# Residual kept in DRAM, normalisations of the combination on ScalarE, and expert weights copied as 16-bit words, in a graph convolution and mixture-of-experts kernel

**Profile.** One profiled execution on the slowest core, in us unless ns is written; L12 is line 12 of the kernel. 1 busy time (PEld: TensorE's weight loads), 2 busy tenths in 40 slices (PEclk: granted clock), 3 DMA queues, 4 the chain that ended last, 5 costly groups with the idle time before them and its releaser, 6 DMA issues.

```text
span 592.2 us, 13199 instructions
## 1 busy us (share of the span) xinstructions
PE 467.4 (79%) x3793; PEld 447.0 (75%) x3793; DVE 443.2 (75%) x1816; ACT 342.9 (58%) x986; POOL 385.1 (65%) x364
## 2 busy tenths in 40 slices
PE   0487898999999977987949779999998998988000
PEld 0476898989998877977848779999988887878000
DVE  2554796989898989888766665554598988989664
ACT  1122436464554524344435356777899999999643
POOL 1865565555454466677777777777777777377770
PEclk9988999999999989999868699999999999999655
DMA  8597877787868681416935346666666667575321
GB/s 197 180 285 253 302 221 261 242 275 237 281 214 303 213 289 69 154 52 226 304 107 153 110 122 183 185 182 181 186 163 187 180 177 189 139 189 138 102 67 44
DMA packets 124117, 111.66 MB, mean 189 GB/s; under 512 B 8048, under 2 KB 110736, under 8 KB 123920
## 3 DMA queue, kind: packets, MB, share of 16 engines
q1 hardware_dynamic: 114112, 93.34, 50.8%
q0 software_dynamic: 8192, 16.79, 10.3%
q10 hardware_dynamic: 1744, 0.69, 0.8%
HBM read 65.18 MB, written 37.75 MB: 174 GB/s over the span
## 4 chain that ended last, share of the span: by engine, by line
PE 30%; DVE 27%; ACT 17%; issue 12%; POOL 6%; DMA 6%; DVEq 0%; SPq 0%; POOLq 0%; ACTq 0%
PE AG L665 9%; PE AG L504 7%; ACT hid L893 6%; PE AG L682 5%; POOL gath L447 4%; ACT gath L866 4%; DVE vv L1024 4%; DMA adj_st<-in_adj 3%; DVE st L967 3%; DMA xhat<-in_x 2%; PE TR L651 2%; DVE sm L1015 2%; PE GP L682 2%; DVE topi L1083 2%; ACT xn L743 2%
## 5 line engine op out<-in xcount | busy, mean ns | idle before, releaser
L447 POOL DMA_INDIRECT gath<-expert_outputs,pos x128 | 131.2, 1025 | 46.2 <-issue 45.9
L437 POOL DMA_INDIRECT expert_inputs<-xhat,pos x128 | 125.9, 983 | 41.1 <-issue 37.7
L665 PE MATMUL AG<-pack,hid 128*128 x768 | 125.2, 287 | 13.1 <-DVE ysb L1303 6.2
L665 PEld LDWEIGHTS AG<-pack,hid 128*128 128x128 f32 x768 | 104.0, 197 | 21.8 <-issue 21.2
L504 PE MATMUL AG<-zp,mask_even 128*128 128x258 f32 (+1 forms) x512 | 79.7, 300 | 10.4 <-DVE vv L1024 8.9
L504 PE MATMUL AG<-zp,mask_odd 128*128 128x258 f32 (+1 forms) x512 | 79.7, 299 | 8.4 <-DVE vv L1024 5.1
L1303 DVE TENSOR_TENSOR ysb<-AG,pack 128x128 f32<-128x128 f32 x192 | 54.5, 284 | 37.6 <-PE AG L665 37.2
L781 ACT ACTIVATE ee<-vv,neg 128x256 f32<-128x256 f32 x64 | 32.6, 509 | 84.0 <-DVE vv L1024 83.2
L893 ACT ACTIVATE hid<-AG,wc 128x128 f32<-128x128 f32 x216 | 66.3, 370 | 23.2 <-PE AG L682 22.9
L414 POOL TENSOR_SCALAR mask_even<-adj_st 128x1024 fp32r<-128x1024 int32 x16 | 48.1, 3007 | 45.1 <-DMA adj_st<-in_adj 33.5
L504 PEld LDWEIGHTS AG<-zp,mask_even 128*128 128x128 f32 x512 | 67.8, 197 | 12.6 <-issue 11.2
(11 more groups left out here) (145 smaller groups left out, 964.9 us busy)
## 6 DMA issues: line engine op xcount, KB each, us to landing
adj_st<-in_adj SPq DMA_DIRECT2D x32, 1024.0 KB, 6.1
expert_inputs<-zero SPq DMA_DIRECT2D x48, 256.0 KB, 8.0
xs<-expert_inputs SPq DMA_DIRECT2D x48, 256.0 KB
expert_outputs<-ysb SPq DMA_DIRECT2D x48, 256.0 KB
xhat<-in_x SPq DMA_DIRECT2D x8, 512.0 KB, 7.5
xhat<-xn SPq DMA_DIRECT2D x8, 512.0 KB, 3.4
out<-h SPq DMA_DIRECT2D x16, 256.0 KB, 2.3
xb<-xhat SPq DMA_DIRECT2D x7, 512.0 KB, 3.5
```

The lines of the kernel that those rows point to most:

```text
L437: pool.indirect_dma_start(xs_d[g][:, :], bass.IndirectOffsetOnAxis(ap=pos[:, b, k, t:t + 1], axis=0), xhat2[:, b * T + t, :], None).then_i ...
L447: pool.indirect_dma_start(gath[c % 4][:, t * KSEL + k, :], None, y_d[g][:, :], bass.IndirectOffsetOnAxis(ap=pos[:, n // T, k, n % T:n % T ...
L665: m = nc.tensor.matmul(YB[r % 2][:, 0:H], hid[:, r % 4, half, :], pack[:, bass.ds(e, 1), W2C + half * H:W2C + (half + 1) * H] .rearrange(" ...
```

**Starting point.**

- median of 3 runs: 595.51 us (594.45 to 597.09)
- profiled execution, its own time: 593.95 us
- its span: 592.2 us
- mean granted TensorE clock: 0.929
- TensorE, VectorE, ScalarE, GpSimd busy: 79%, 75%, 58%, 65% of the span
- chain that ended last: TensorE, VectorE, ScalarE, issue, GpSimd, DMA: 30%, 27%, 17%, 12%, 6%, 6%

**Computes.**

```python
# masks: adj == 1, and (adj == 1) & (adj != 1), which is empty; deg = max(sum of the mask, 1)
def conv(x, w_rel, w_root, b):
    out = jnp.einsum('bnd,de->bne', x, w_root) + b
    for r in range(R):
        agg = jnp.einsum('bij,bid->bjd', masks[r], x) / deg[r]
        out = out + jnp.einsum('bjd,de->bje', agg, w_rel[r])
    return out
# graph layer: h = elu(conv(elu(conv(layernorm(x)))))
x = x + _L0_gnn_ref(_layernorm(x), ...)

def _L0_ffn_ref(x, ...):
    gate_logits = x @ gate_w + gate_b
    topk_vals, topk_idx = jax.lax.top_k(gate_logits, 2)
    topk_w = jax.nn.softmax(topk_vals, axis=-1)
    h = jax.nn.relu(jnp.einsum('bsh,ehf->bsef', x, w1) + b1)
    expert_out = jnp.einsum('bsef,efh->bseh', h, w2) + b2
    sel = jnp.take_along_axis(expert_out, topk_idx[:, :, :, None], axis=2)
    moe = jnp.sum(topk_w[..., None] * sel, axis=2)
    y = x + moe
    return layernorm(y) * gamma + beta
x = x + _L0_ffn_ref(_layernorm(x), ...)
```

**Modification.**

- The residual x1b of each batch is stored to DRAM in the convolution phase (keep_x1) and loaded by quads (x1_load) into one of two buffers; mean2, std2 and ScalarE's recomputation of the residual go. VectorE's second elu waits until the store of the batch before has landed, and the store of batch 6 comes ahead of the loads of the expert weights in the queue.
- ScalarE normalises all four tiles of a quad (two before); VectorE none (two before).
- TensorE and VectorE load the expert numbers of 16 tiles at once, every second round.
- The copy of 258 float32 words of weights is written as one of 516 int16 words.
- The last part of a quad's combination runs in the first tile of the next round.

```diff
--- before.py
+++ after.py
@@ -49,6 +49,7 @@
     x_v = x_d.rearrange("b (t p) d -> p (b t) d", p=P)
     out_v = out_d.rearrange("b (t p) d -> p (b t) d", p=P)
     adj_v = adj_d.rearrange("b (i p) j -> b p i j", p=P)
+    x1_d = nc.dram_tensor("residual", (P, NT, H), f32).ap()
     SLOTS = [n * OCT * P for n in NO]
     xs_d = [nc.dram_tensor(f"expert_inputs_{g}", (SLOTS[g], H), f32).ap() for g in range(NG)]
     y_d = [nc.dram_tensor(f"expert_outputs_{g}", (SLOTS[g], H), f32).ap() for g in range(NG)]
@@ -66,8 +67,6 @@
 
 
         xhat2 = sb("xhat2", [P, NT, H])
-        mean2 = sb("mean2", [P, NT])
-        std2 = sb("std2", [P, NT])
         gates = sb("gates", [P, NT, KSEL])
         pos = sb("pos", [P, NB, KSEL, T], i32)
         EPAD = 2
@@ -165,7 +164,7 @@
         rc1 = sb("rc1", [P, QT])
         nmc = sb("nmc", [P, QT])
         yc = xh1[:, 0:QT, :]
-        uc = xh1[:, QT:2 * QT, :]
+        uc = [xh1[:, QT:2 * QT, :], xb[:, 0:QT, :]]
         oc = h1[:, :, :].rearrange("p (u t) d -> p u t d", u=2)
 
 
@@ -203,6 +202,8 @@
         dve_rstd = sem("dve_rstd")
         pool_xh1, act_xh2 = sem("pool_xh1"), sem("act_xh2")
         xh2_kept = sem("xh2_kept")
+        x1_kept = sem("x1_kept")
+        x1_in = [sem(f"x1_in{u}") for u in range(2)]
         pe_gate, dve_m1, pe_rank, dve_rank = sem("pe_gate"), sem("dve_m1"), sem("pe_rank"), sem("dve_rank")
         dve_carry = sem("dve_carry")
         pe_cnt, dve_cnt, dve_pos = sem("pe_cnt"), sem("dve_cnt"), sem("dve_pos")
@@ -216,7 +217,7 @@
         passed, passed_pool = sem("passed"), sem("passed_pool")
         dve_gath = sem("dve_gath")
         dve_varc, act_lnc, act_rsc = sem("dve_varc"), sem("act_lnc"), sem("act_rsc")
-        dve_rstdc, act_x1c, act_nc = sem("dve_rstdc"), sem("act_x1c"), sem("act_nc")
+        dve_rstdc, act_nc = sem("dve_rstdc"), sem("act_nc")
         act_gated = sem("act_gated")
 
         def wait(eng, s, v):
@@ -255,7 +256,6 @@
         block = ctx.enter_context(nc.Block())
 
         LAG = 2
-        ACT_NORMS = 2
         AHEAD = 3
         N_SMALL = 11
         N_DCONST = 10
@@ -284,6 +284,18 @@
                 sp.dma_start(xhat2[:, bass.ds(b * T, T), :].rearrange("p t d -> p (t d)"),
                              xn2[:].rearrange("p t d -> p (t d)")).then_inc(xh2_kept, 16)
 
+            def keep_x1(b):
+
+                sp.wait_ge(dve_h, pair_no(1, b + 1, PAIRS - 1) + 1)
+                sp.dma_start(x1_d[:, b * T:(b + 1) * T, :], x1b[:]).then_inc(x1_kept, 16)
+
+            def x1_load(c):
+
+                wait(sp, dve_out, c - 1)
+                if c < 2:
+                    sp.wait_ge(x1_kept, 16 * NB)
+                sp.dma_start(uc[c % 2], x1_d[:, c * QT:(c + 1) * QT, :]).then_inc(x1_in[c % 2], 16)
+
             def clear(pieces):
 
                 for g, z in pieces:
@@ -294,6 +306,8 @@
 
                 load_x(b)
                 copy_x(b)
+                if b > 2:
+                    keep_x1(b - 3)
                 for p in range(2):
                     adj_load(b, p)
                 clear(pieces)
@@ -322,10 +336,12 @@
             per = -(-len(pieces) // (NB - 1))
             for b in range(1, NB):
                 step_loads(b, pieces[(b - 1) * per:b * per])
+            keep_x1(NB - 3)
             keep(NB - 3)
             sp.wait_ge(pe_ag, pair_no(1, NB - 1, PAIRS))
             sp.wait_ge(dve_mask, NB * PAIRS)
             sp.wait_ge(pool_mask, NB * PAIRS)
+            keep_x1(NB - 2)
             sp.dma_start(pack[:, :, 0:F], w1_d.rearrange("e h f -> h e f")).then_inc(pack_in, 16)
             w2_v = w2_d.rearrange("e (c p) h -> c p e h", p=P)
             for c in range(FH):
@@ -363,6 +379,7 @@
                     xs_load(2 * o + 4, g4, 0)
                 if u is not None:
                     out_store(o - C0, u)
+                    x1_load(o - C0 + 2)
                 y_store(2 * o + 1, g, 1)
 
             def arrived(g):
@@ -373,9 +390,13 @@
             for q in range(3):
                 xs_load(q, 0, q % 2)
             keep(NB - 1)
+            keep_x1(NB - 1)
             for g in range(NG):
                 start, end = O0[g], O0[g + 1] - 2
                 for o in range(start, end):
+                    if o == C0 - 2:
+                        x1_load(0)
+                        x1_load(1)
                     oct_io(o, g, o % 2 if o >= C0 else None)
                 if g + 1 < NG:
                     arrived(g + 1)
@@ -383,6 +404,8 @@
                     oct_io(end + u, g, u if end >= C0 else None, following=(g + u, g + 1))
             for c in range(CT, CQ):
                 out_store(c, c % 2)
+                if c + 2 < CQ:
+                    x1_load(c + 2)
             for u in range(2):
                 sp.wait_ge(o_out[u], 16 * CQ // 2)
                 sp.wait_ge(y_out[u], 16 * O0[NG])
@@ -653,8 +676,9 @@
 
             def experts_before(s):
 
+                n = 2 * OCT if s < O0[NG] * OCT else LAG
                 return nc.values_load_multi_w_load_instructions(
-                    emap[0:1, bass.ds(s, OCT)], engines=(mybir.EngineType.PE,), min_val=0, max_val=E - 1,
+                    emap[0:1, bass.ds(s, n)], engines=(mybir.EngineType.PE,), min_val=0, max_val=E - 1,
                     skip_runtime_bounds_check_because="place_tiles() clamps them to 0..E-1")[1]
 
             def down(s, r, e):
@@ -668,8 +692,10 @@
                                          start=(half == 0), stop=(half == FH - 1))
                 m.then_inc(pe_y, 1)
 
-            def oct(o, first=False, last=False, early=False, tight=False):
-                ex = experts_before(o * OCT)
+            def oct(o, last=False, early=False, tight=False):
+                if o % 2 == 0:
+                    before[:] = experts_before(o * OCT)
+                ex = before[o % 2 * OCT:]
                 for r in range(OCT):
                     u, t = r // QT, r % QT
                     if t == 0:
@@ -683,7 +709,7 @@
                                              wc[:, r, half * P:(half + 1) * P],
                                              xsT[:, u, t * P:(t + 1) * P], start=True, stop=True)
                     m.then_inc(pe_up, 1)
-                    if not (first and r < LAG):
+                    if s >= LAG:
                         down(s - LAG, (r - LAG) % OCT, ex[r])
                     if early:
                         routing(s)
@@ -698,8 +724,9 @@
             pe.wait_ge(dve_v, 2 * NB * PAIRS)
             pe.wait_ge(pack_in, 16 * (2 + FH))
             pe.wait_ge(dve_tiles, 1)
+            before = []
             for o in range(EARLY):
-                oct(o, first=o == 0, early=True)
+                oct(o, early=True)
             pe.wait_ge(dve_tiles, NG)
             pe.wait_ge(dve_cnt, NG)
             oct(EARLY, tight=True)
@@ -868,17 +895,12 @@
 
             def combine(c):
 
-                wait(act, dve_out, c)
+                rsqrt(mvc[:, :, 1], dve_varc, c + 1, lnc[:], rc0[:], act_lnc, act_rsc)
+
+            def combine_norm(c):
+
+                act.wait_ge(dve_rstdc, c + 1)
                 for t in range(QT):
-                    nc.scalar.activation(uc[:, t, :], xhat2[:, bass.ds(c * QT + t, 1), :].rearrange("p o d -> p (o d)"),
-                                         ACT.Identity, scale=std2[:, bass.ds(c * QT + t, 1)],
-                                         bias=mean2[:, bass.ds(c * QT + t, 1)]).then_inc(act_x1c, 1)
-                rsqrt(mvc[:, :, 1], dve_varc, c + 1, lnc[:], rc0[:], act_lnc, act_rsc)
-
-            def combine_norm(c):
-
-                act.wait_ge(dve_rstdc, c + 1)
-                for t in range(ACT_NORMS):
                     m = nc.scalar.activation(yc[:, t, :], yc[:, t, :], ACT.Identity, scale=rc0[:, t:t + 1],
                                              bias=nmc[:, t:t + 1])
                 m.then_inc(act_nc, 1)
@@ -1039,6 +1061,7 @@
                 dve.wait_ge(act_e, pair_no(1, i, p) + 1)
                 n = link(V.scalar_tensor_tensor(mm_[:, r], ee[:, r, :, :], 1.0, vv[:, r, :, :], ALU.min, ALU.max))
                 wait(dve, act_xh2, (i - 1) * T)
+                wait(dve, x1_kept, (i - 1) * 16)
                 me.wait(n)
                 V.scalar_tensor_tensor(x1b[:, 2 * p:2 * p + 2, :], mm_[:, r], -1.0,
                                        xhat2[:, bass.ds((i - 1) * T + 2 * p, 2), :], ALU.add, ALU.add)\
@@ -1047,12 +1070,6 @@
             def stats2(i, p):
                 dve.wait_ge(dve_h, pair_no(1, i, p) + 1)
                 ln_stats(1, lambda t: x1b[:, t, :], (2 * p, 2 * p + 1))
-
-            def keep_stats(b):
-
-                link(V.scalar_tensor_tensor(std2[:, bass.ds(b * T, T)], mv[:, 1, :, 1], EPS, rstd[:, 1],
-                                            ALU.add, ALU.mult))
-                link(V.tensor_copy(mean2[:, bass.ds(b * T, T)], mv[:, 1, :, 0]))
 
             def make_mask(b, p, parity):
 
@@ -1194,8 +1211,6 @@
                         convolved(0, i, p, parity, lambda: elu1(i, p - 1))
```

(57 more changed lines are left out.)

**After the run.** Run time went up by 1.4%.

The changed kernel takes 600.91 us (median of 4, 600.39 to 602.81) against 594.98 us for the kernel before beside it. The ratio is 1.0145 (95% interval 1.0097 to 1.0194): slower. The profiled execution has a span of 601.1 us, 8.9 us more than the 592.2 us of before.

The account below looks back on a forecast made before the run. GpSimd's gathers were taken to set the end and ScalarE to bind the combining rounds; -4.5 (rounds), -2 (convolution), -0.5 (register loads) and +0.7 (tail) gave about -6.3 us, so 589.2 us, range 583 to 598 us.

Parts of the forecast that it names:

- GpSimd's gathers set the end: End of kernel: GpSimd issues 128 indirect gathers from 401 us, about 1.3 us apart, running to 578 us.
- the rounds before 514 us count through the hole in them: Rounds 12 to 19: work saved there counts until GpSimd's 7.2 us wait is closed; 6 us at most, 4.5 counted.
- later rounds count nothing: Expert rounds after GpSimd's wait ends at 514 us: savings there were taken to add nothing.
- ScalarE binds the rounds: Rounds carrying the combination: ScalarE was taken as the limit, 29.9 of 30 us busy, against VectorE's 27.0.
- 1.52 us off: Combining rounds: four residual activations a quad leave ScalarE, 1.52 us in the chain.
- 0.76 us on: Combining rounds: two normalisations added to ScalarE, about 0.76 us at the same rate.
- save 0.76 us a round: Combining rounds: ScalarE's net saving, 0.76 us of a 10.2 us round.
- loading the expert numbers for two rounds at once brings 0.5 us: Register loads in the expert rounds: one load for two rounds was claimed to save 0.5 us.
- the 16-bit copy takes the same time as the 32-bit one: VectorE's weight copy: twice the elements, each expected twice as fast, so unchanged time.
- A slower 16-bit copy: VectorE's weight copy keeps the 32-bit rate per element: +0.14 us a tile, or +0.4; about 606 us; slower overall given 0.16.
- the two small operations a batch in the convolution phase are worth 2 us: Convolution phase, VectorE on the chain: two small operations a batch go, 2.7 us in all, 2 counted.
- The tail, +0.7 us for four normalisations in a row: After the last gather: two more normalisations on ScalarE in place of a parallel pair, costing 0.7 us.

**Why the prediction was wrong.**

The prediction was 589.2 us from a kernel at 595.5 us, faster; the kernel takes 600.9 us against 595.0 us, ratio 1.0145. The main cause: two more normalisations of a quad on ScalarE lie on a loop between ScalarE and VectorE that sets the length of a round, and the ScalarE work that was taken away did not lie on it. Done alone in the kernel before, the move of the normalisations took eight rounds from 81.6 to 87.0 us (86.5 with the whole change) and the time to a ratio of 1.0086; with two of the four normalisations back on VectorE, the changed kernel went from a ratio of 1.0145 to 1.0058. That is about 5 us either way. The change as a whole has a ratio 0.006 above that of the moved normalisations alone, at equal rounds; the intervals (1.0097 to 1.0194 and 1.0052 to 1.0120) just overlap, and what this part is, if it is one, is open.

**That GpSimd's gathers set the end, and that the rounds before 514 us count through the hole in them: right.** The hole is GpSimd's wait for the third group's expert outputs: the last store of that group was sent at 510.1 us before and at 515.2 after, and the hole ends 4.2 and 4.1 us later. Its end moved from 514.3 to 519.3 us, by as much as the eight rounds ahead of it lengthened (4.9 us), and the end of the kernel with it; that is 5.0 of the 8.9 us between the two profiled executions. That later rounds count nothing: wrong. It would hold only if the last group's outputs were in DRAM before GpSimd came to them. In the changed kernel their store was sent at 559.2 us (549.7 before) and took 4.2 us to land, to 563.4; GpSimd was ready at 562.7 us, and two new holes cost 2.7 us. The first, 1.1 us beyond the usual pause, is the wait for this store. What ends the second, 1.6 us, one gather later, is open; the profile shows no releaser.

**That ScalarE binds the rounds, so that 1.52 us off and 0.76 us on save 0.76 us a round: wrong, and this is the step that failed.** It was read from ScalarE's busy time, 29.9 of 30 us. That number was true, but it said nothing on where the work stood. Each round runs through a loop: ScalarE scales the gathered rows (2.4 us), VectorE takes 5.7 us for sums, statistics and Newton step along with five tiles' copies and additions, then ScalarE normalises, does the relus that follow and scales the next quad. The recomputed residual ran on ScalarE inside VectorE's 5.7 us. With it gone ScalarE waits there, 1.31 us a round. With four activations of the same size put back at that place, eight rounds grew by 0.9 us only, not by the 12 us of the work. So the term that was mis-priced is the 1.52 us taken off; the 0.76 us put on came in almost full. The normalisations run behind the 5.7 us. They took 0.9 us of ScalarE's round before and take 1.67 after, and the round grew from 10.2 to 10.8 us. In the kernel before the loop and ScalarE's sum of work seem to have been about equally long: with the residual off ScalarE, the normalisations shared again and the loads made for each round, eight rounds took 81.1 us against 81.6. And where all four normalisations are on ScalarE, the residual taken off changes eight rounds from 87.0 to 86.5 us. Either way the removal is worth 0.1 us a round, where 1.5 had been booked.

**That loading the expert numbers for two rounds at once brings 0.5 us: wrong.** VectorE stood 0.6 us at the head of every round for the load of 13 numbers; with 21 numbers it stands 1.1 to 1.6 us at the head of every second round, and TensorE, which loads 16 numbers there instead of 8, stands about 0.9 us. The total wait hardly falls. With two normalisations back on VectorE the round without a load gains nothing, because the loop holds it at 10.1 us, while the round with the load is 10.9 us: ScalarE waits 0.6 to 0.8 us for TensorE's first product, right ahead of the scaling. Undoing both double loads in that kernel took eight rounds from 83.8 to 81.1 us, 0.3 us a round, and the ratio from 1.0058 to 1.0023; in time this is at the limit of what the intervals can tell. In the changed kernel itself the price is hidden in these rounds: with all four normalisations ScalarE does not wait at that place, the rounds are even, and eight take 86.5 us with the double load and 87.0 in the kernel before with four normalisations and a load for each round. It shows only once the normalisations are shared again.

**That the 16-bit copy takes the same time as the 32-bit one: right.** 516 int16 words take 295 ns, 258 float32 words 301 ns. A slower 16-bit copy, named as the strongest way to a slower kernel, did not come; the kernel is slower by another cause. The Trainium skill, VectorE: DVE Perf Modes, section "Mode 4×_2P — both tricks at once", lets an operation of one source between SBUF and SBUF deal with four 16-bit elements in a cycle, and "Mode 2×_2P — use both read ports for one tensor" with two 32-bit ones. By that both copies take the same number of cycles, and the trace agrees.

**That the two small operations a batch in the convolution phase are worth 2 us: not shown.** The first gather starts at 400.1 us against 401.2. In the kernel before with only the split of the normalisations changed, whose convolution phase is identical, it starts at 399.2; over all runs with the changed first phase it lies between 395.5 and 401.7 us. A gain of 2 us is not resolved, nor is a cost of the stores of the residual. The stores did not hold up the expert weights: the first weight copy starts at 305.6 us, 306.9 before.

**The tail, +0.7 us for four normalisations in a row: right in kind.** From the start of the last gather to the end it is 15.6 us against 15.2 in the kernel before, and 14.8 us in the changed kernel with two normalisations back on VectorE.

**What to carry to other kernels.**

When two in-order engines hand the same data to and fro, do not price a moved operation by the fuller engine's busy time: follow one round from hand-over to hand-over, and see whether the operation lies while the engine would wait for the other (free) or behind the last hand-over (full price). An engine at 100% can hold work that only fills a wait; the test is to put work of the same size back at that place and see whether the round grows. Register loads made half as often but twice as long gain nothing where the rounds without them are held by something else, and they cost where an engine on the loop waits behind them.

**What the runs showed of the hardware.**

- VectorE's SBUF to SBUF copy took 301 ns for 258 float32 and 295 ns for 516 int16 words a partition: the time went by bytes, not by elements.
- Loading the numbers of the experts into VectorE's registers left it standing 0.6 us for 13 numbers in the kernel before. In the changed kernel with two normalisations back on VectorE it was 0.4 to 0.7 us for 13 numbers and 1.1 to 1.2 us for 21, at the same place behind an operation of 0.3 us; in the changed kernel itself 1.5 to 1.6 us for 21.
- TensorE stood 0.9 to 1.1 us at the head of every second round for 16 numbers in the changed kernel with two normalisations back on VectorE, and at most 0.4 us for 8 numbers at the head of a round with the loads made for each round.
- At these places the profile puts the wait down to a relu or a copy of weights that had been done more than 1 us before, or to nothing; of what the engine does there, only the register load is left.
